# Scan states laid end to end, and the first chunk's front moved ahead of the weight loads and VectorE's setup

**Profile.** One profiled execution on the slowest core, in us unless ns is written; L12 is line 12 of the kernel. 1 busy time (PEld: TensorE's weight loads), 2 busy tenths in 40 slices (PEclk: granted clock), 3 DMA queues, 4 the chain that ended last, 5 costly groups with the idle time before them and its releaser, 6 DMA issues.

```text
span 3267.2 us, 53223 instructions
## 1 busy us (share of the span) xinstructions
PE 2929.2 (90%) x18304; PEld 2225.0 (68%) x18304; DVE 3031.7 (93%) x2455; ACT 3006.6 (92%) x5633; POOL 2943.1 (90%) x1829
## 2 busy tenths in 40 slices
PE   5899898999899998999999999999989988999985
PEld 3776766776767766667667677677667666676664
DVE  4999999999999999999999999999999999999995
ACT  4999999999999999999999999999999999999994
POOL 2889999999999999999999999999999999999996
PEclk9999999999999999999999999999999999999997
DMA  2223222232322232222222222322222322222221
GB/s 76 94 83 95 93 90 87 81 97 93 96 91 88 80 97 91 91 92 84 95 91 92 90 91 83 97 91 92 91 91 83 97 91 91 91 82 94 90 87 45
DMA packets 102208, 290.53 MB, mean 89 GB/s; under 512 B 11371, under 2 KB 36150, under 8 KB 101942
## 3 DMA queue, kind: packets, MB, share of 16 engines
q1 hardware_dynamic: 101942, 287.12, 27.7%
HBM read 276.84 MB, written 10.24 MB: 88 GB/s over the span
## 4 chain that ended last, share of the span: by engine, by line
PE 42%; ACT 23%; DVE 12%; POOL 11%; issue 11%; SPq 0%; DVEq 0%; DMA 0%; POOLq 0%; ACTq 0%
PE y_ps L331 13%; POOL hc L819 9%; ACT da L677 8%; PE m_ps L364 6%; ACT w L623 6%; DVE hc L931 6%; PE g_ps L331 6%; PE m_ps L373 4%; PE m_ps L426 4%; DVE g_ps L918 3%; ACT L664 3%; PE m_ps L380 2%; PE m_ps L387 2%; PE g_ps L450 2%; PE g_ps L451 2%
## 5 line engine op out<-in xcount | busy, mean ns | idle before, releaser
L819 POOL TENSOR_TENSOR hc<-hc,c_all 128x1000 f32<-128x1000 f32 x1024 | 2346.3, 2311 | 225.1 <-DVE hc L931 210.7
L931 DVE TENSOR_TENSOR_SCAN hc<-da,g_ps 128x1012 f32<-128x1012 f32 x1024 | 2270.3, 2250 | 127.7 <-PE g_ps L331 58.1
L677 ACT ACTIVATE da<-delta,a_neg 128x498 f32<-128x498 f32 x2048 | 1330.9, 698 | 5.8 <-DVE hc L931 5.0
L331 PEld LDWEIGHTS y_ps<-ident,hc 128*125 128x125 f32 x8192 | 1044.0, 194 | 299.4 <-issue 183.3
L331 PE MATMUL y_ps<-ident,hc 128*125 128x128 f32 x8192 | 1115.2, 281 | 42.1 <-POOL hc L819 42.0
L623 ACT ACTIVATE w<-ut,bt 125x256 f32<-125x256 f32 x2048 | 891.8, 496 | 0.5
L331 PE MATMUL g_ps<-ident,w 125*128 125x125 f32 x4096 | 569.6, 285 | 226.1 <-DVE hc L931 219.3
L331 PEld LDWEIGHTS g_ps<-ident,w 125*128 125x128 f32 x4096 | 467.1, 147 | 277.0 <-DVE hc L931 264.5
L918 DVE TENSOR_TENSOR g_ps<-u,g_ps 128x1000 f32<-128x1000 f32 x512 | 608.5, 1188 | 42.7 <-PE g_ps L451 42.0
L364 PE MATMUL m_ps<-zt,convw 128*128 128x500 f32 x1024 | 473.3, 584 | 0.7 <-ACT zt L560 0.7
L364 PEld LDWEIGHTS m_ps<-zt,convw 128*128 128x128 f32 x1024 | 189.0, 190 | 151.8 <-issue 120.7
(11 more groups left out here) (59 smaller groups left out, 2133.6 us busy)
## 6 DMA issues: line engine op xcount, KB each, us to landing
c_all<-c_rows SPq DMA_DIRECT2D x512, 500.0 KB, 3.6
xin<-x_t SPq DMA_DIRECT2D x32, 375.0 KB, 7.6
out<-out_sb SPq DMA_DIRECT2D x32, 250.0 KB
c_rows<-dbl SPq DMA_DIRECT2D x64, 31.2 KB, 1.6
c_all<-f_conv_w SPq DMA_DIRECT2D x1, 512.0 KB
c_all<-b_conv_w SPq DMA_DIRECT2D x1, 512.0 KB
hc<-f_in_w SPq DMA_DIRECT2D x1, 128.0 KB
inw<-f_in_w SPq DMA_DIRECT2D x1, 128.0 KB
```

The lines of the kernel that those rows point to most:

```text
L331: return pe.matmul(dst, src, ident[0:rows, 0:rows], start=first, stop=last, is_transpose=True, skip_group_check=True)
L677: op = act.activation(states(da[n % RING])[j].rearrange("p (s t) -> p s t", s=SC)[:, :, 1:T], steps, ACT.Exp, scale=a_neg[:, p % 2, db, 2 ...
L819: pool.tensor_tensor(hc, hc, c_all[:, pair % CRING], ALU.mult).then_inc(hc_ready, 1)
L931: dve.tensor_tensor_scan(h[n % HRING][:, 0:UC], da[n % RING][:], g_ps[n % 2][:, 0:UC], 0.0, ALU.mult, ALU.add).then_inc(scanned, 1)
```

**Timings so far.**

- median of 3 runs (lowest, highest): 3269.98 us (3268.59, 3270.75)
- the profiled execution's own time: 3269.01 us
- its span in the trace: 3267.2 us
- mean granted TensorE clock: 0.971 of 2.4 GHz
- PE busy: 2929.2 us (90%)
- DVE busy: 3031.7 us (93%)
- ACT busy: 3006.6 us (92%)
- POOL busy: 2943.1 us (90%)
- DMA, mean: 89 GB/s

**Computes.**

```
h  = tokens(x) @ weight.T + bias                     # 64 sequences x 250 tokens x 128
z  = layernorm(h)
for each direction:                                  # forward, backward
    xi, zg = split(z @ in_proj.T)                    # 256 channels each
    xc = silu(causal_conv4(xi) + conv_b)
    dt, B, C = split(xc @ x_proj.T)                  # 8, 16, 16
    delta = softplus(dt @ dt_w.T + dt_b)
    for t in 250 steps:                              # 256 channels x 16 states
        s = exp(delta[t] * A) * s + delta[t] * B[t] * xc[t]
        y[t] = sum over states of s * C[t]
    out_dir = ((y + xc * D) * silu(zg)) @ out_proj.T
h  = h + layernorm((out_f + out_b) / 2 + z) * g + b
out = h + layernorm(h)
```

**Modification.** Two things are changed together. (1) The two states of a tile lie end to end: `da` and `hc` have 1000 columns, in `g_ps` the tile is columns 12 to 1011 (`LEAD` = 12), so that the first state still ends at the bank's edge and each matmul stays in one bank. The scan covers 1000 columns, there is no gap to be zeroed, and POOL takes `hc` as one run. (2) The four loads that the first tokens need (x, two of token weights, the identity) come first and the last three of those count on a semaphore of their own, `tokens_loaded`. PE waits only for these and for the row of ones in `xin` before `tokens(0)` and `turn(0)`, and for all loads and VectorE's setup before the first convolution. DVE takes the first `statistics` ahead of its wait for all loads; ACT takes the first tokens and `norm_z` ahead of it. The loads of `eyes`, `lng` and `lnb` go to the end of the list.

```diff
-UC = BANK + TC
+LEAD = BANK - TC
...
-        da = [sb(f"da{j}", [128, UC]) for j in range(RING)]
-        h = [sb(f"hc{j}", [128, 2 * BANK]) for j in range(HRING)]
+        da = [sb(f"da{j}", [128, 2 * TC]) for j in range(RING)]
+        h = [sb(f"hc{j}", [128, 2 * TC]) for j in range(HRING)]
...
-        loads = [(tokw[0:K2], tok_w.rearrange("h p n -> p h n")), (tokw[K2:K2 + 1, 1, :], tok_b),
-                 (lng[:], ln_g.partition_broadcast(TP)), (lnb[:], ln_b.partition_broadcast(TP)),
-                 (ident[:], eye), (eyes[:], eye3)]
+        first_loads = [(tokw[0:K2], tok_w.rearrange("h p n -> p h n")), (tokw[K2:K2 + 1, 1, :], tok_b), (ident[:], eye)]
+        loads = []
...
+        loads += [(eyes[:], eye3), (lng[:], ln_g.partition_broadcast(TP)), (lnb[:], ln_b.partition_broadcast(TP))]
         LOADED = 16 * len(loads)
-        SETUP_DVE = 1 + RING + 2 + 1 + 1 + 2 * TAPS + 1 + 4
+        SETUP_DVE = 1 + RING + 1 + 1 + 2 * TAPS + 1 + 4
...
-            return tile[:, 0:TC], tile[:, BANK:UC]
+            return tile[:, 0:TC], tile[:, TC:2 * TC]
+
+        def across(g):
+            return g[:, LEAD:LEAD + 2 * TC]
...
             sp.dma_start(xin[0:K2], x_v[0]).then_inc(x_loaded, 16)
+            for dst, src in first_loads:
+                sp.dma_start(dst, src).then_inc(tokens_loaded, 16)
             for dst, src in loads:
                 sp.dma_start(dst, src).then_inc(loaded, 16)
...
         def _(pe):
-            pe.wait_ge(loaded, LOADED)
...
-                            at = e * BANK + j * TP
+                            at = LEAD + e * TC + j * TP
...
-                    pe.matmul(g[:, 0:TC], pick[:, 2 * r, :], upper(dbl[p % 2][0:K2, :]), start=True, stop=True)
-                    pe.matmul(g[:, BANK:UC], pick[:, 2 * r + 1, :], upper(dbl[p % 2][0:K2, :]),
+                    pe.matmul(g[:, LEAD:BANK], pick[:, 2 * r, :], upper(dbl[p % 2][0:K2, :]), start=True, stop=True)
+                    pe.matmul(g[:, BANK:BANK + TC], pick[:, 2 * r + 1, :], upper(dbl[p % 2][0:K2, :]),
...
-            pe.wait_ge(setup_dve, SETUP_DVE)
+            pe.wait_ge(tokens_loaded, 16 * len(first_loads))
+            pe.wait_ge(setup_dve, 1)
             tokens(0)
             turn(0)
+            pe.wait_ge(loaded, LOADED)
+            pe.wait_ge(setup_dve, SETUP_DVE)
...
         def _(act):
-            act.wait_ge(loaded, LOADED)
-            act.activation(a_neg[:], a_neg[:], ACT.Exp).then_inc(setup_act, 1)
...
-            act.wait_ge(setup_dve, SETUP_DVE)
             tokens(0)
             norm_z(0)
+            act.wait_ge(loaded, LOADED)
+            act.activation(a_neg[:], a_neg[:], ACT.Exp).then_inc(setup_act, 1)
+            act.wait_ge(setup_dve, 2)
             zt_copy(0)
...
             load_set(EXP_SET)
+            act.wait_ge(setup_dve, SETUP_DVE)
             for n in range(DA_AHEAD):
                 decay(n)
...
-                hc = paired(h[n % HRING])
-                pool.tensor_tensor(hc, hc, c_all[:, pair % CRING], ALU.mult).then_inc(hc_ready, 1)
+                hc = h[n % HRING][:]
+                pool.tensor_tensor(hc, hc, c_all[:, pair % CRING].rearrange("p n t -> p (n t)"), ALU.mult).then_inc(hc_ready, 1)
...
         def _(dve):
+            dve.memset(xin[K2:K2 + 1, :, :], 1.0).then_inc(setup_dve, 1)
             dve.memset(zt[:], 0.0).then_inc(setup_dve, 1)
             for j in range(RING):
                 dve.memset(da[j][:], 0.0).then_inc(setup_dve, 1)
-            for j in range(2):
-                dve.memset(g_ps[j][:, TC:BANK], 0.0).then_inc(setup_dve, 1)
-            dve.memset(xin[K2:K2 + 1, :, :], 1.0).then_inc(setup_dve, 1)
...
-                g = paired(g_ps[n % 2])
+                g = across(g_ps[n % 2]).rearrange("p (n t) -> p n t", n=2)
...
-                dve.tensor_tensor_scan(h[n % HRING][:, 0:UC], da[n % RING][:], g_ps[n % 2][:, 0:UC], 0.0,
-                                       ALU.mult, ALU.add).then_inc(scanned, 1)
+                dve.tensor_tensor_scan(h[n % HRING][:], da[n % RING][:], across(g_ps[n % 2]), 0.0,
+                                       ALU.mult, ALU.add).then_inc(scanned, 1)
...
+            wait_drained(dve, "tokens", 0, 0)
+            statistics(0, h0[0], 0)
             dve.wait_ge(loaded, LOADED)
             dve.tensor_copy(pick[:], eyes[:, 0:NS].unsqueeze(2).broadcast_to([K2, NS, 128])).then_inc(setup_dve, 1)
...
-            wait_drained(dve, "tokens", 0, 0)
-            statistics(0, h0[0], 0)
```

More of the change, by code:

```diff
@@ L200, in audio_tower_kernel @@
         m_ps = [ctx.enter_context(nc.psum_tensor(f"m_ps{j}", [128, BANK], F32)) for j in range(2)]
+        tokens_loaded = sem("tokens_loaded")
         loaded = sem("loaded")
@@ L244, in audio_tower_kernel @@
                       (dskip[:, d], d_skip), (outw[:, d], out_w)]
+        loads += [(eyes[:], eye3), (lng[:], ln_g.partition_broadcast(TP)), (lnb[:], ln_b.partition_broadcast(TP))]
         LOADED = 16 * len(loads)
-        SETUP_DVE = 1 + RING + 2 + 1 + 1 + 2 * TAPS + 1 + 4
+        SETUP_DVE = 1 + RING + 1 + 1 + 2 * TAPS + 1 + 4
         def states(tile):
-            return tile[:, 0:TC], tile[:, BANK:UC]
+            return tile[:, 0:TC], tile[:, TC:2 * TC]
+        def across(g):
+            return g[:, LEAD:LEAD + 2 * TC]
         def upper(tile):
             return tile.bitcast(BF16).rearrange("p (t two) -> p t two", two=2)[:, :, 1]
-        def paired(tile):
-            return tile[:, 0:2 * BANK].rearrange("p (n t) -> p n t", n=2)[:, :, 0:TC]
         def wait_drained(eng, *j):
@@ L949, in _ @@
             statistics(0, h0[0], 0)
+            dve.wait_ge(loaded, LOADED)
+            dve.tensor_copy(pick[:], eyes[:, 0:NS].unsqueeze(2).broadcast_to([K2, NS, 128])).then_inc(setup_dve, 1)
+            for d in range(2):
+                for k in range(TAPS):
+                    dve.tensor_tensor(convw[d][:, k, :], xiw[d], cwb[:, d, k, :],
+                                      ALU.mult).then_inc(setup_dve, 1)
+                for db in range(2):
+                    dve.tensor_scalar(skipw[:, d, db, :], ident[:], dskip[:, d, db:db + 1], None,
+                                      ALU.mult).then_inc(setup_dve, 1)
+            dve.wait_ge(setup_act, 1)
+            dve.tensor_scalar(a_neg[:], a_neg[:], -1.0, None, ALU.mult).then_inc(setup_dve, 1)
             for m in range(PHASES):
```

**Effect.** The edit saved 0.54% of the run time.

The changed kernel took 3252.2 us (median of 4 runs, 3251.92 to 3255.46), the kernel before 3270.36 (4 runs, 3268.59 to 3271.64): a ratio of 0.9946, 95% interval 0.9932 to 0.996. The terms behind the forecast did worse than the total.

A forecast was written before the change was run, and what follows sets the result against it. Bound: a path through VectorE, POOL, ACT and TensorE, with 4 of a pair's 32 scans on it, no single engine. 3269.01 (profiled) - 10.7 (start) - 3.3 (scan) = 3255.0 us; range of 8 in 10: 3246 to 3264.

The forecast's parts named there:

- First loads, tokens, statistics: Start: first load landed and tokens at about 5.7 us, statistics done before 15, ahead of the other loads.
- `loaded` moves by 0.2: Start: all loads seen between 0 and 0.7 us later than at 15.17; 0.2 taken.
- VectorE's setup as cover: Start: VectorE's setup, 15.17 to 19.97, hides beside POOL's 5.43 us chain; convolution at 20.60, 10.87 us earlier.
- later than 22: Sign of being wrong: first convolution starting after 22 us, where 20.3 to 21.5 was expected.
- The scan's price: VectorE's scan: 12 of 1012 columns fewer save 26.7 ns of 2250, in proportion.
- The rule that I had weighed: Skill's price for a two-input fp32 VectorE operation, N + 151 cycles: 12.5 ns for 12 columns, 1.6 us in all.
- Scans on the path: Steady pairs: 4 of 32 scans count, 0.107 us a pair, 3.3 us over 31; with 8, 6.6 us.
- the tie at 1648.39: A scan in a pair, released by VectorE's own multiplication or the sum behind POOL; POOL's side taken, 4 scans not 8.
- POOL's single run at nothing: POOL's multiplication with `hc` as one run of 1000 instead of two of 500: priced at 0.
- The slower rival: POOL's multiplication over one run of 1000 takes 79 ns more or worse; at 100 ns, 3276.7 us; chance 0.08.
- VectorE as the bound: Rival: VectorE limits the pairs, so all 27.3 us of scan savings pass, 3231 us, or half, 3245; chance 0.17.
- its three waits: VectorE's three waits in a pair, 2.58 of 99.17 us together, should get longer, not shorter.

The follow-up runs named there:

- `fetch_held`: Changed kernel with SP waiting for all loads before it fetches the second chunk's x: 3252.74 us, ratio 0.9938 to the kernel before.
- `old_order_held`: Changed kernel with the second x's fetch waiting for all loads, and all loads in the order of the kernel before: 3252.12 us, ratio 0.9944.
- `dve_held`: Changed kernel with VectorE's setup held until POOL's first chain is done: 3252.0 us, ratio 0.9938 to the kernel before.
- `scan1012`: Changed kernel with 12 zero columns ahead of both states, scanned with them, so the scan covers 1012 columns again: 3266.32 us, ratio 0.9981.
- the halves: Two runs against the kernel before: changed start with old layout, 3264.24 us (0.9977); new layout with old start, 3260.81 us (0.9965).
- the control: The changed kernel itself, run again beside the follow-up runs: 3253.95 us, ratio 0.9945 to the kernel before.
- `best`: Changed kernel; POOL's first power before its load wait, second x's fetch after loads, first direction's convolution weights first, first convolution awaiting these alone: 3245.6 us, ratio 0.9926.

**Why the prediction was right, and where it was not.**

- **First loads, tokens, statistics: right.** 5.35 and 9.79 us against 5.7 and "before 15".
- **`loaded` moves by 0.2: wrong by 1.75.** I wrote that on SP "the three postponed loads are the only thing moved". They were not: the fetch of x, held back by the tokens until 23.84 before, went out at 12.75. Holding it shows 0.7 to 0.8 us of the loss; the rest is open, and an early place of `lng` and `lnb` did not bring it back. By the Trainium skill ("DMA: Bandwidth & Descriptors", section "Why a DMA increments its semaphore by 16 and not by 1") a copy over 125 partitions runs on 5 of the 16 engines. The trace of `fetch_held` agrees with few of them at work on the last loads, for from 13 to 16 us the 16 engines are busy 0.23, 0.15 and 0.16 of the time. In `old_order_held` they are busy 0.90, 0.84 and 0.56 of that time: there many engines were still at work, on loads that had been issued 2 us later.
- **VectorE's setup as cover: wrong, the step that failed worst.** "It becomes the cover of `power`, `norm_z` and `turn`" counted the two engines as if they ran side by side for nothing. POOL's chain to the end of `shift` took 4.31 us in place of 1.92; with 0.26 behind it, 2.65 us more than the 5.43 taken from the old start. `dve_held` shows that VectorE's work beside POOL's was the cause. The convolution gained 6.2 us in place of 10.7, and started later than 22, which I had named as a sign of being wrong.
- **The scan's price: right.** 25 ns measured, 26.7 taken. The Trainium skill ("DVE: opcode table, instruction layouts, handler registers and perf-mode slots", section "Datapath and trigger behaviour") says that the scan runs at half throughput; two cycles a column at the 0.96 GHz that the prediction used would be 25.0 ns for 12 (an estimate), and the rows agree. The rule that I had weighed, 12.5 ns, is given for `tensor_tensor` and does not hold for a scan.
- **Scans on the path: 8 a pair, not 4.** I had both and took POOL's side of the tie at 1648.39. In the pair after, the scan moved by -0.14 us while the sum that it was to wait for moved by -0.02, so it does not wait for that sum. The path is VectorE's from the statistics through six scans, behind two that POOL passes on: 8 x 25 ns = 0.20, measured 0.22, over 31 distances 6.8 us in place of 3.3. It is the rows that say 8, and not the sum: among kernels with the same scan the most frequent distance differs by up to 0.08 us, three scans' worth (98.92 to 99.00 with the short scan, 99.16 to 99.22 with the long one).
- **POOL's single run at nothing: right** (2314 against 2311; `scan1012`). The slower rival, which needed 79 ns more, falls.
- **VectorE as the bound: falls.** 32 scans gave it 0.8 us a pair, 0.22 came through, and its three waits grew as forecast.

So 14.0 was forecast for the profiled execution and 13.55 came, out of a start 4.3 too large and a scan about 3.5 too small. That the total was right is partly luck. The medians differ by more, 18.2: the first profile of the kernel before is 1.35 below its median, that of the changed one 3.26 above. By the medians of the halves the start is worth 7.8 us in place of 10.7, and the layout 11.2 in place of 3.3.

The layout gives more than its share of the most frequent distance. From the second `zt` copy to the last, the three profiles with the long scan take 2975.2 to 2977.6 us and the eleven with the short one 2964.7 to 2968.2, in the mean 10.1 less. The most frequent distance explains about 7 of that. The rest lies in stretched pairs. From the third distance on, 29 of 87 are over 0.1 us above their profile's median with the long scan, and 56 of 319 with the short one; each of the 85 has a stretch of TensorE's lower clock in it, though most such stretches cost nothing. Why a shorter scan should mean fewer pairs that pay for it is not settled.

**What to carry to other kernels.**

Work that is put beside other work is not free because it sits on another engine: ask what both read, and price the short step by a row in which they overlapped, not by one in which it ran alone. When a wait is taken from the front of a chain, list everything that it had held back on each queue, the next transfer included. Where two waits end within hundredths of a microsecond, carry both into the sum, and after the run see which of the two rows moved with the step behind them.

**What the runs showed of the hardware.**

- A POOL step of 0.2 us took 1.26 and 1.48 us beside VectorE's cast and products of two SBUF inputs, and ended when these ended (18.43 against 18.34, 21.48 against 21.42). The Trainium skill ("Advanced Engine Details and Errata", section "GPSIMD Details") says that the two share a read and a write interface, with conflicts where VectorE has two SBUF inputs or runs in a two-port mode; the trace agrees for these two steps, though it does not show in which mode the cast ran. `vareps` and `rstd`, beside products as well, lost only 0.05 and 0.02, so not every overlap costs.
- Which stretches get TensorE's lower clock, and for how long, changes between runs, and the price depends on the place. The first distance between `zt` copies in the control, with stretches of 2 us in it, and then the first distance in `best`:

```profile
24.61:94.94 70.33, 57.41 (x236) 35.69 (x237) 38.71 (x30) 52.01 (x92) 36.24 (x24) 0.85 0.20 65
...
46.00:48.00 2.00, 0.16 (x1) 0.00 (x0) 0.00 (x0) 2.00 (x5) 0.95 (x1) 0.50 0.00 0
48.00:50.00 2.00, 1.41 (x7) 1.44 (x8) 0.00 (x0) 0.92 (x2) 0.00 (x0) 0.50 0.00 0
50.00:52.00 2.00, 2.00 (x11) 2.00 (x11) 0.00 (x0) 0.00 (x0) 0.00 (x0) 0.50 0.00 0
```

```profile
16.71:84.47 67.76, 52.75 (x227) 33.26 (x228) 42.13 (x43) 51.90 (x93) 36.19 (x24) 0.90 0.22 73
```

In the control the clock is at its lower level, 1.2 GHz, for 13.7 us, from 41.5 to 55.2. TensorE does little in parts of it (0.16 us of the stretch from 46 to 48) and then works without a pause, alone and at half the clock. `best` has this place at the lower level too, but for 10.2 us (34.6 to 44.8). In the control the distance takes 2.6 us more, with TensorE busy 4.7 us longer. All fourteen profiles fall into these two kinds: from the first convolution to the second `zt` copy the nine with 10.2 us take 66.4 to 67.0 us, the five with 13.7 take 69.0 to 69.7. So up to 3 us of a start's gain can be hidden or lent by this in a single profile. Most steady pairs lose nothing to their lower stretches (99.17 us at a mean clock of 1.00 and of 0.97), since there the other engines hide it; the stretched ones lose 0.14 to 0.84 us.
